# Finding the range of the attention outputs from batches gathered by head through DRAM

**Trace summary.** The page is one execution under the profiler, slowest core; times in us unless marked ns, Lnnn a source line. Parts: engine busy times, 40 slices in busy tenths (PEclk is TensorE's granted clock), DMA queues, the critical chain, the costliest instruction groups (busy, mean ns, idle before and its releaser), DMA issues.

```text
span 853.0 us, 19520 instructions; the slowest of 8 cores (844.8 to 853.0 us)
## 1 busy us (share of the span) xinstructions
PE 812.3 (95%) x7399; PEld 526.3 (62%) x7406; DVE 671.5 (79%) x1476; ACT 528.8 (62%) x685; POOL 430.7 (50%) x592
## 2 busy tenths in 40 slices
PE   5899999998999999999999999999999899999996
PEld 5899999787884333333333333333333478888885
DVE  3777666497999999999999999999997645454434
ACT  3544444597881588888998888888888132332221
POOL 5338433164664745567787875655540413323333
PEclk9999999999999999999999999999999999999999
DMA  8765554069783444234432222212201001112221
GB/s 198 201 189 185 186 186 148 2 232 312 269 306 146 126 143 135 90 135 142 143 116 58 76 88 88 88 56 78 89 14 51 2 27 60 53 38 64 87 63 37
DMA packets 30892, 100.32 MB, mean 118 GB/s; under 512 B 4144, under 2 KB 6320, under 8 KB 30672
## 3 DMA queue, kind: packets, MB, share of 16 engines
q1 hardware_dynamic: 30800, 99.08, 36.0%
HBM read 67.54 MB, written 27.33 MB: 111 GB/s over the span
## 4 chain that ended last, share of the span: by engine, by line
DVE 48%; PE 40%; issue 6%; DMA 4%; ACT 1%; POOL 0%; POOLq 0%; SPq 0%; DVEq 0%; ACTq 0%
DVE neg_max L1177 32%; PE pc L486 16%; PE pA L1618 6%; PE pG L1596 6%; PE pU L1596 6%; DVE qT L1187 2%; DMA xin<-x 2%; DVE K L1220 2%; DVE pair_excess L683 2%; DVE K L1217 2%; DMA qkv_scratch<-vt 2%; DVE qkv_neg_min L671 1%; PE pq L570 1%; DVE vt L665 1%; DVE attn_own L681 1%
## 5 line engine op out<-in xcount | busy, mean ns | idle before, releaser
L1177 DVE TENSOR_REDUCE neg_max<-pS 128x2 f32<-128x512 f32 x512 | 320.3, 699 | 0.5 <-PE pS L980 0.5
L1119 ACT ACTIVATE probs<-pST,exp_scale 128x1024 f32<-128x1024 f32 x256 | 276.0, 1116 | 41.7 <-PE pST L1016 36.9
L1048 PE MATMUL pO<-probs,V 128*32 128x256 f32 x2048 | 163.0, 391 | 0.9 <-ACT ot L1126 0.9
L980 PE MATMUL pS<-K,Q 32*128 32x256 bf16 x518 | 100.3, 273 | 5.7 <-DVE neg_max L1177 1.9
L1422 POOL TENSOR_TENSOR prod_lo<-raw,prod_hi 128x512 fp32r<-128x512 f32 x36 | 46.8, 1301 | 110.8 <-ACT prod_hi L1491 110.8
L993 PE MATMUL pS<-K 128*128 128x256 bf16 x506 | 98.8, 277 | 3.8 <-DVE neg_max L1177 1.9
L1016 PE MATMUL pST<-qT,K 32*128 32x256 bf16 x1024 | 100.0, 272 | 0.0
L980 PEld LDWEIGHTS pS<-K,Q 32*128 32x128 bf16 x518 | 29.0, 92 | 90.9 <-DVE neg_max L1177 46.2
L309 POOL TENSOR_TENSOR gray_lo<-gray,gray_hi 128x516 fp32r<-128x516 f32 x32 | 41.7, 1303 | 83.0 <-ACT gray_hi L348 83.0
L907 POOL TENSOR_SCALAR neg_max_parts<-neg_max 128x16 bf16<-128x16 f32 x64 | 16.6, 260 | 130.6 <-DVE neg_max L1177 130.6
L1507 ACT ACTIVATE K<-pG 128x512 f32<-128x512 f32 x36 | 21.6, 599 | 98.4 <-PE pG L1596 98.4
(11 more groups left out here) (292 smaller groups left out, 1853.6 us busy)
## 6 DMA issues: line engine op xcount, KB each, us to landing
xin<-x SPq DMA_DIRECT2D x32, 768.0 KB, 4.7
raw<-qkv_scratch SPq DMA_DIRECT2D x32, 768.0 KB, 4.7
qkv_scratch<-qk SPq DMA_DIRECT2D x16, 1024.0 KB, 4.6
qkv_scratch<-vt SPq DMA_DIRECT2D x16, 512.0 KB, 5.5
weight_of_expert<-expert_weights_scratch SPq DMA_DIRECT2D x30, 256.0 KB, 3.2
K<-Q SPq DMA_DIRECT2D x64, 64.0 KB, 2.0
gate_raw<-gate_t SPq DMA_DIRECT2D x4, 576.0 KB, 6.0
up_raw<-up_t SPq DMA_DIRECT2D x4, 576.0 KB, 5.5
```

Of the source, the lines that this page charges most:

```text
L980: return nc.tensor.matmul(bank_of("scores", n, c)[:, qt, :], Q[r][rows, g, qt * P:qt * P + P], K[r][rows, g, :], start=True, stop=True)
L1048: last = nc.tensor.matmul(pO[32 * j:32 * j + 32, g % 2, :], V[r][:, kt, 8 * (g // 2) + 2 * j + g % 2, :], pr_[g % 2][:, j, kt, :], start=( ...
L1119: nc.scalar.activation(pr_[g % 2][:, 2 * h2:2 * h2 + 2, :, :], pST[h2][:, :, :, :], ACT.Exp, scale=esc[:, 0:1]).then_inc(s_exp, 1)
L1177: nc.vector.tensor_reduce(nm[n % 2][:, :, h], bank_of("scores", n, c)[:, :, :], AXX, ALU.max, negate=True).then_inc(s_free, 1)
```

**Timings so far.**

- time, median of 3 runs: 852.03 us (850.12 to 852.38)
- profiled execution: 854.7 us, span of its slowest core 853.0 us
- TensorE busy: 812.3 us (95%)
- VectorE busy: 671.5 us (79%)
- ScalarE busy: 528.8 us (62%)
- GpSimd busy: 430.7 us (50%)
- granted TensorE clock, mean over the span: 0.994 to 0.997 on all cores
- share of 16 DMA engines taken by the main queue: 36.0%, 99.08 MB
- maxima of the scores (VectorE, 128x512): 512 of 699 ns, 320.3 us
- exponentials (ScalarE, 128x1024): 256 of 1116 ns, 276.0 us
- chain that ended last, by engine: VectorE 48%, TensorE 40%, DMA 4%

**Reference program.**

```python
B, N, C, H, D = 32, 256, 256, 16, 16
h = edge_filter(x)                                # (B, N, C)
xq = fake_quant(h, axis=-1)
qkv = xq @ fake_quant(qkv_w, axis=0).T + qkv_b    # split into q, k, v by head
attn = softmax(einsum('bhnd,bhmd->bhnm', fake_quant(q), fake_quant(k)) / sqrt(D))
out = einsum('bhnm,bhmd->bhnd', attn, fake_quant(v)).transpose(0, 2, 1, 3).reshape(B, N, C)
oq = fake_quant(out)      # one scale from min and max of the whole tensor
h = layernorm(h + oq @ fake_quant(proj_w, axis=0).T + proj_b)
h = layernorm(h + moe_ffn(h))                     # 16 experts, 4 of them a token, 2 shared
```

**Patch.** The images from 4 to 27 are no longer transposed on TensorE. SyncE stores their undivided outputs from `ot` to a DRAM scratch, half an image at a time in rows of 512 bytes, and gathers four images at once so that each partition holds one head's 16 outputs and its denominator for 128 tokens. The store of a second half goes out at the head of SyncE's turn, before the placing of Q, the load and the weight pieces; the store of a first half goes out at the end of the turn. For each of six batches VectorE takes one reciprocal, GpSimd multiplies and forms differences of the halves, clamped at zero, and VectorE takes maximum and minimum with four combined operations. `DIRECT` has eight images in place of six. The weights of the last stage are loaded and split in 25 pieces in place of 13. The edges of the core's own images, which used to be loaded in the last image of attention, are loaded once the range of the outputs is known.

```diff
...
 CHOSEN = 3e38
-DIRECT = [*range(OWN), B - 2, B - 1]
-LATER = [n for n in range(B) if n not in DIRECT]
-BATCHES = [LATER[8 * b:8 * b + 8] for b in range(4)]
+DIRECT = [*range(OWN), *range(B - 4, B)]
+BATCHES = [list(range(n, n + 4)) for n in range(OWN, B - 4, 4)]
+QUEUE = range(OWN, B - 4)
 HEADS = [2, 0, 1, 3, 1, 2, 0, 3, 2, 1, 0, 3, 2, 1, 0, 3]
...
                 order.append(("scores", ahead, c))
-            if slot in (0, 8) and n > 0:
+            if slot in (0, 8) and n > 0 and n - 1 in DIRECT:
                 order.append(("outputs", n - 1, slot // 8))
...
+    outs = nc.dram_tensor("outputs_scratch", (len(BATCHES), 4, 2, 4, P, P), F32).ap()
...
         K = [k_place[r][:, 0:G * N].rearrange("p (g n) -> p g n", g=G) for r in range(3)]
-        rden_of, most_of, least_of = (k_place[2].bitcast(F32)[:, 512 * (t + 1):512 * (t + 2)] for t in range(3))
+        beside_K = [k_place[r].bitcast(F32)[:, 512 if r == 2 else 1536:] for r in range(3)]
+        folded = beside_K[2][:, 0:4 * P].rearrange("p (d q) -> p d q", d=4)
+        rden_of = beside_K[2][:, 4 * P:5 * P]
+        other = beside_K[0].rearrange("p (t c) -> p t c", t=2)
+        ot = [t.rearrange("p (u q) -> p u q", u=2) for t in (beside_K[2][:, 5 * P:9 * P], beside_K[1])]
         Q_only = {j: [k_place[r][:, t * G * N:(t + 1) * G * N].rearrange("p (g n) -> p g n", g=G) for r in range(2)] for t, j in ((1, 1), (2, 3))}
...
         s_sl, s_whi, s_ws = sem("ffn_staged"), sem("split_hi"), sem("expert_weights_stored")
-        PIECES = 4
+        PIECES = 8
         HP = KC * NE * I // PIECES
...
                 pieces.append((raw_, hi, lo, dram, slice(q * HP, q * HP + HP)))
-        LOAD_FROM, SPLIT_FROM = 2, 6
+        LOADS = {n: range(3 * (n - 2), min(3 * (n - 2) + 3, len(pieces))) for n in range(2, 11)}
+        SPLITS = {n: range(2 * i, 2 * i + 2 + (n == 25)) for i, n in enumerate((*range(2, 10), 13, 17, 21, 25))}
+        assert [k for r in LOADS.values() for k in r] == [k for r in SPLITS.values() for k in r] == list(range(len(pieces)))
...
             s_only = [sem(f"single_heads_placed{r}") for r in range(2)]
-            s_batch = sem("batch_scaled")
+            s_put, PUT = s_x, 16 * HALF
+            s_get, GOT = s_w, 80
+            s_fold, FOLDED = s_wi, 16
+            s_taken, TAKEN = s_ib, 1
+            s_rq, INVERTED = s_zero, 2
             s_full, s_free, s_hi, s_m = (sem(n) for n in ("score_bank_filled", "score_bank_emptied", "max_high", "max_parts"))
...
+                def put(n, h):
+                    sp.wait_ge(s_ot, 2 * n + h + 1)
+                    b, i = divmod(QUEUE.index(n), 4)
+                    sp.dma_start(outs[b, i, h].rearrange("w p q -> p w q"),
+                                 ot[h][:, :, :].rearrange("p u (s q) -> p (u s) q", s=2)).then_inc(s_put[h], 16)
+                def get(b):
+                    for h in range(2):
+                        sp.wait_ge(s_put[h], PUT + 64 * (b + 1))
+                    if b > 0:
+                        sp.wait_ge(s_taken, TAKEN + 4 * b)
+                    sp.dma_start(gathered[:, :, :], outs[b].rearrange("i h w (j x) q -> (i h w j) x q", j=J)[:, 0:D + 1, :]).then_inc(s_get, 16)
                 for n in range(B):
+                    for b in range(len(BATCHES)):
+                        if n == BATCHES[b][-1] + 4:
+                            get(b)
+                    if n - 3 in QUEUE:
+                        put(n - 3, 1)
                     place(n)
...
                         load(sp, n + 2)
-                    k = n - LOAD_FROM
-                    if 0 <= k < len(pieces):
+                    for k in LOADS.get(n, ()):
                         raw_, _, _, dram, cols = pieces[k]
                         sp.dma_start(flat(raw_)[:, cols], flat(dram)[:, cols]).then_inc(s_sl, 16)
+                    if n - 2 in QUEUE:
+                        put(n - 2, 0)
...
-                def scale_batch(b):
-                    cols = slice(256 * (b % 2), 256 * (b % 2) + 32 * len(BATCHES[b]))
-                    emptied(pool, "outputs", BATCHES[b][-1], 1)
-                    nc.gpsimd.tensor_tensor(most_of[:, cols], most_of[:, cols], rden_of[:, cols], ALU.mult).then_inc(s_batch, 1)
-                    nc.gpsimd.tensor_tensor(least_of[:, cols], least_of[:, cols], rden_of[:, cols], ALU.mult).then_inc(s_batch, 1)
+                def after_fold(b, step):
+                    if b > 0 or step > 0:
+                        pool.wait_ge(s_fold, FOLDED + 8 * b + step)
+                def scale_outputs(b, q):
+                    rows = gathered[:, 4 * q:4 * q + 4, :]
+                    if q == 0:
+                        pool.wait_ge(s_get, GOT + 16 * (b + 1))
+                        pool.wait_ge(s_rq, INVERTED + b + 1)
+                    after_fold(b, q + 2 * (q // 2))
+                    nc.gpsimd.tensor_tensor(rows, rows, rden_of.unsqueeze(1).broadcast_to([P, 4, P]), ALU.mult).then_inc(s_fold, 1)
+                def fold(b, h):
+                    pool.wait_ge(s_taken, TAKEN + 4 * b + 2 * h)
+                    after_fold(b, 4 * h + 2)
+                    nc.gpsimd.tensor_tensor(folded, gathered[:, 8 * h:8 * h + 4, :], gathered[:, 8 * h + 4:8 * h + 8, :],
+                                            ALU.subtract).then_inc(s_fold, 1)
+                    after_fold(b, 4 * h + 3)
+                    nc.gpsimd.tensor_scalar(folded, folded, BIG, 0.0, ALU.min, ALU.max).then_inc(s_fold, 1)
...
                     for b in range(len(BATCHES)):
-                        if n == BATCHES[b][-1] + 2:
-                            scale_batch(b)
-                    k = n - SPLIT_FROM
-                    if 0 <= k < len(pieces):
+                        since, last = n - BATCHES[b][-1], b == len(BATCHES) - 1
+                        if since == 3:
+                            scale_outputs(b, 0)
+                            scale_outputs(b, 1)
+                        if since == (3 if last else 4):
+                            fold(b, 0)
+                            scale_outputs(b, 2)
+                        if since == (3 if last else 5):
+                            scale_outputs(b, 3)
+                        if since == (4 if last else 5):
+                            fold(b, 1)
+                    for k in SPLITS.get(n, ()):
                         raw_, hi, lo, _, cols = pieces[k]
...
                                 keep_clock(nc, 2, pO[:, :, :], identb, pint[:, :, 0:256])
-                        if slot in (0, 8) and n > 0:
+                        if slot in (0, 8) and n - 1 in DIRECT:
                             R(n - 1, slot // 8)
...
                     act.wait_ge(s_pv, 4 * n + 2 * h + 2)
-                    if n > 0:
+                    if n - 1 in DIRECT:
                         filled(act, "outputs", n - 1, h)
+                    if n - 1 in QUEUE:
+                        act.wait_ge(s_put[h], PUT + 16 * (QUEUE.index(n - 1) + 1))
                     nc.scalar.copy(ot[h][:, :, :], pO[:, :, :]).then_inc(s_ot, 1)
...
                         evac(n - 1, 1)
-                    k = n - SPLIT_FROM
-                    if 0 <= k < len(pieces):
+                    for k in SPLITS.get(n, ()):
                         raw_, hi, _, _, cols = pieces[k]
...
-                def cols_of(n, h):
-                    k = 32 * (LATER.index(n) % 16) + 16 * h
-                    return slice(k, k + 16)
...
                     filled(dve, "outputs", n, h)
-                    o = rden[h][:, :] if n in DIRECT else rden_of[:, cols_of(n, h)]
-                    nc.vector.reciprocal(o, by_head(n, h)[:, :, D]).then_inc(s_nc, 1)
+                    nc.vector.reciprocal(rden[h][:, :], by_head(n, h)[:, :, D]).then_inc(s_nc, 1)
...
-                    dve.wait_ge(s_nc, 2 * n + h + 1)
                     k = 2 * DIRECT.index(n) + h
+                    dve.wait_ge(s_nc, k + 1)
                     out_ = attn_of(n)[:, :, P * h:P * h + P].rearrange("p t (u d) -> p t u d", d=D)
...
                 def minimum(n, h):
+                    k = 2 * DIRECT.index(n) + h
                     emptied(dve, "outputs", n, h)
-                    k = 2 * DIRECT.index(n) + h
-                    return nc.vector.tensor_reduce(omn[:, k:k + 1], attn_of(n)[:, :, P * h:P * h + P], AXY, ALU.min)
-                def most(n, h):
-                    nc.vector.reduce_max(most_of[:, cols_of(n, h)], by_head(n, h)[:, :, 0:D], AXX)
-                def least(n, h):
-                    nc.vector.tensor_reduce(least_of[:, cols_of(n, h)], by_head(n, h)[:, :, 0:D], AXX, ALU.min).then_inc(s_free, 1)
-                def extremes(b):
-                    cols = slice(256 * (b % 2), 256 * (b % 2) + 32 * len(BATCHES[b]))
-                    k = 2 * len(DIRECT) + b
-                    dve.wait_ge(s_batch, 2 * b + 1)
-                    nc.vector.reduce_max(omx[:, k:k + 1], most_of[:, cols], AXX)
-                    dve.wait_ge(s_batch, 2 * b + 2)
```

(59 more changed lines are left out.)

**After the run.** The kernel needs nearly the same time, 0.41% more.

The changed kernel takes 855.74 us (median of 14 runs, 852.42 to 887.9) against 851.99 us before: ratio 1.0041, interval 1.0027 to 1.0056. It is slower by 0.4%, where 836 us were forecast. Ratios and intervals are taken without the occasional slow execution (the 887.9 us), in which cores run at a lower clock whatever the kernel, while medians and ranges include it. The profiled execution is the fastest of the 14, 852.42 us with a span of 850.7 us, so its trace holds all of the mechanism but somewhat less than the median's loss.

The account below looks back on a forecast made before the run. VectorE was taken to bound the attention stage. Savings of 37.0 and 2.6 us less additions of 18.0, 1.5 and 0.8 us gave 19.3 us; 852 - 19.3 + 3.3 returned by ScalarE and TensorE made 836 us, range 826 to 846.

Parts of the forecast that it names:

- have an image or more to land: SyncE's transfers in attention: the stores and gatherings were taken to have an image or more of time to land.
- The gain itself: VectorE, attention: transposes, reciprocal, maximum and minimum cost 0.77 us a half, so 37.0 us leave the path over 24 images.
- The added VectorE work: VectorE, six batches: one reciprocal and four combined operations each, 18.0 us for the combined operations and 1.5 us for reciprocals.
- The 3 us allowed for ScalarE: Attention: ScalarE, with 10.1 us an image, and the chain through TensorE should return some 3 us of the gain.
- The later load of the edges: After attention: the load of the edges, about 5 us, still ends before the residual needs it.
- The named risk: 512-byte-row stores and SyncE's waits delay ScalarE copies and placing of Q 1.1 us in 24 images: 859 us; slower: 0.07.

**Why the prediction was wrong.**

The forecast was 836 us, 16 us faster than 852; measured was 855.74 us, 0.4% slower than before (1.0027 to 1.0056).

**The main cause.** The step that failed was that the stores and gatherings "have an image or more to land". It looked at the time a transfer has to land and not at what SyncE, which works in order, must wait for before it may issue one, nor at what is issued behind. The gathered outputs have one buffer. SyncE stands at each gather from the second on until VectorE is done with the batch before, up to 13.4 us at a time, and then issues the gather of 1,088 KB and a store of 256 KB ahead of the placing of Q for the next image. That placing landed 6.0 us after its issue, in the stall followed through the trace, where 2.1 is usual. TensorE waited 2.1 to 3.5 us for it in four batches (9.0 to 12.2 us a core). After 28 of the 32 waits its granted clock fell to 0.50, the 1.2 GHz level, for 3 to 4 us in 25 cases and about 7 us in three. The image concerned took 12.7 to 16.3 us in place of 11.1, 12.3 us a core in all. With only VectorE's last operation on each half batch moved four slots earlier, so that the gather could be issued sooner, and SyncE's order untouched, the kernel took 842.36 us, ratio 0.9897 to before; some 1.2 us of that gain are the edit's own, from shorter second halves. With the gather put behind the placing and VectorE's first reading of it put seven slots later, it took 842.62 us, ratio 0.9886. So the stalls and what they brought cost some 12 us by the ratios, as in the trace (12.3 us a core). The store of 256 KB has its share: with only that store put behind the placing, the waits fell to 3.0 to 8.6 us a core and the time to 849.23 us, ratio 0.9958.

**The gain itself was sized well.** Taking transposes, reciprocal, maximum and minimum off an image was put at 1.54 us, from 11.76 to 10.2: an image without batch work and weight pieces measured 10.3. The attention stage before took 371.4 us from the first addition to Q to the last. With the four long images at 11.1 us it would have taken 357.3 us on the traced core, 14.1 us less, where 16 were forecast for the whole kernel. It took 358.7 to 359.1 us with gather and reading both later, and 356.5 and 356.7 us on the two cores without a wait when the buffer was freed earlier.

**The added VectorE work was near in sum, wrong in its parts.** One reciprocal of 128x128 was put at 0.25 us, with no row behind it, and took 0.94. The combined operations over 128x512 were put at 0.75 us of pace. Those for the minimum had 0.61; those for the maximum, whose output is one of their inputs, had 0.61 to 0.97, and what lengthened them is not shown. Together a batch cost 3.5 us (0.8 for the reciprocal's image, 1.2 and 1.5 for the two halves) against 3.25 in the sum, a difference of 1.5 us over six batches.

**The 3 us allowed for ScalarE came out, in part by luck.** They were set aside because ScalarE's exponentials and copies make 10.1 us an image. By those alone it did not limit: in a clean image VectorE is busy throughout and ScalarE less. What filled ScalarE were the pieces of the last stage's weights, two conversions of 0.67 us an image, which the sum did not name. Two images of the traced core, without and with two pieces (start and end, length, busy us of TensorE, weight loads, VectorE, ScalarE and GpSimd, then granted clock, DMA share and GB/s):

```profile
403.29:413.60 10.31, 10.31 (x140) 3.69 (x136) 10.31 (x19) 9.66 (x11) 9.08 (x15) 1.00 0.42 123
359.50:370.41 10.91, 10.83 (x140) 3.91 (x136) 10.59 (x19) 10.55 (x13) 9.34 (x15) 1.00 0.76 239
```

Five images of 10.9 us in place of 10.3 make the 3 us.

**The later load of the edges** cost nothing, as forecast: from the reduction of the range to the layer norm's first statistics it is 9.8 us before and after. (From that reduction to the end of the kernel the cores take 188.0 to 188.1 us against 187.7, a loss of 0.3 to 0.4 us that is not explained.)

**The named risk had the right object and the wrong course.** It held that the 512-byte rows of the stores and the waits in SyncE's order would delay ScalarE's copies and the placing of Q by 1.1 us in every image. The clean images were not delayed; the loss sat in four images.

**A second loss, only in part explained.** From the last addition to Q to the reduction of the range the kernel before took 11.4 us on all cores. The changed one took 11.2 us on four cores and 14.8 on the other four, and those four have a granted clock of 0.50 in that stretch, the first four 1.00. With the buffer freed earlier, three cores took 11.1 or 11.2 us and five 13.5 to 14.8; with gather and reading both later, all eight took 13.5 to 15.8. Why one core's clock falls there and another's does not is open. The executions without a trace fit a loss by the clock: the slowest core's mean granted clock was 0.982 in the traced one, the fastest, and 0.976 in the two slowest (858.5 and 859.6 us). Why they fell more is open too.

**What to carry to other kernels.**

Before a transfer is moved ahead in an in-order issuer, look at what its wait ends on, and at what stands behind it: here a wait on a single buffer, out of sight in any count of bytes or busy time, delayed a transfer of 64 KB that the whole pipeline needed. Putting the urgent small transfer first is no cure by itself when the large one has a deadline as well; give room at either end, by freeing the buffer earlier or by reading the new data later. Where TensorE must not idle, price a stall with what its clock gives up afterwards.

**What the runs showed that was not expected.**

- Stalls of the same length can cost very different amounts. In the changed kernel 29 waits of TensorE of 2.1 to 2.7 us made an image 1.6 to 2.2 us longer where the clock stayed at 1.00 (four cases), 2.8 to 3.4 us where it was 0.50 for 3 to 4 us (23 cases), and 4.0 and 4.2 us where it was 0.50 for about 7 us (two cases). With the gather put behind the placing of Q, one core's waits of VectorE of 0.15 to 0.6 us left the clock at 1.00 and lengthened an image by at most 0.6 us; another's wait of 2.82 us was followed by a clock of 0.50 for more than 6 us and an image of 16.6 us in place of 11.1. The Trainium skill ("TensorE: Matmul & The Clock Gate", section "HAM oscillation — how this bites in real kernels") tells of a kernel in which waits for transfers between short stretches of matmuls bring the clock down every time. The trace agrees for 28 of the 32 waits; after four the clock stayed up.
- A reciprocal is dear per element: 0.94 us for 128 a partition, where a combined operation over 512 has 0.68. The Trainium skill ("VectorE: DVE Perf Modes", section "First, the fixed hardware budget") says that Reciprocal is an iterative divide with a repeat count of 8. The trace agrees in that it is much dearer: 7.3 ns for each element of a partition against 1.3 for the combined operation, between five and six times.
- The order of the same transfers in SyncE alone moved the kernel from 849.23 us, with the second half's store behind the placing of Q, to 868.16 us, with SyncE's wait for the buffer at the head of its turn and the gather behind placing and load.
- The mean of the eight cores hid the loss. The cores' spans averaged 847.8 us after and 847.3 before, and the slowest core took 853.9 against 850.3 us. Losses that vary from core to core, as those of the stalls and of the last stretch do, cost a metric of the slowest core more than they cost the mean.
